# Moving the token-mixing work of a recurrence stage to earlier steps

### What is the reference?

```python
# layer 1 and layer 2 conditioning: an LSTM over 64 time steps, state 64 x 256
a = x_t @ Wx + b + prev_h @ Wh
i, f, o = sigmoid(a[:, :H]), sigmoid(a[:, H:2*H]), sigmoid(a[:, 2*H:3*H])
g = tanh(a[:, 3*H:])
next_c = f * prev_c + i * g
next_h = o * tanh(next_c)
...
# layer 1 feed-forward: token mixing
x_prev = concatenate([zeros, x[:, :-1, :]], axis=1)
xr = mu_r * x + (1.0 - mu_r) * x_prev
xk = mu_k * x + (1.0 - mu_k) * x_prev
r = sigmoid(xr @ W_r.T)
k_act = square(relu(xk @ W_k.T))
out = r * (k_act @ W_v.T)
```

### Which lines change?

All operations stay; their places in the slot change. The difference and the two key mixes of a chunk are computed by VectorE at (3, 1) of the slot that ends the chunk, no longer at (0, 0) of the next slot. On TensorE the product k moves from step 1 to the end of step 0, r from step 2 to the end of step 1, and v from the end of step 2 to behind layer 0's recurrent part of step 2. The operations of ScalarE and VectorE between them move by about one place or one step, and so does the split of the first LSTM's next input (x1) and of the second LSTM's input (x2).

```diff
--- before.py
+++ after.py
@@ -686,8 +686,8 @@
                 for s in range(CT):
                     if st["S1"] is not None:
                         h_part(0, st["S1"], s)
-                    if st["F"] is not None and s in (1, 2):
-                        f_part({1: "k", 2: "r"}[s], st["F"])
+                    if st["F"] is not None and s == 2:
+                        f_part("v", st["F"])
                     if st["S2"] is not None:
                         x_part(1, st["S2"], s)
                         h_part(1, st["S2"], s)
@@ -695,8 +695,8 @@
                         x_part(0, st["S1"], s + 1)
                     elif has_next(st["S1"]):
                         x_part(0, st["S1"] + 1, 0)
-                    if st["F"] is not None and s == 2:
-                        f_part("v", st["F"])
+                    if st["F"] is not None and s in (0, 1):
+                        f_part("kr"[s], st["F"])
                     if isinstance(q, int) and (q, s) == (1, 1):
                         open_banks(pe, 1)
                     early(pe, q, s, router, turn)
@@ -748,26 +748,24 @@
                 st = stages(q)
                 f = st["F"]
                 if f is not None:
-                    if (s, l) == (0, 1):
+                    if (s, l) == (0, 0):
                         mix_high("k", f)
                     if (s, l) == (1, 0):
+                        act.wait_ge(sg("f_done"), 3 * f + F_AT["k"])
+                        act.activation(flat3(kact), bank[1][:], ACT.Relu, scale=s_relu).then_inc(sg("k_relu"), 1)
                         mix_high("r", f)
                     if (s, l) == (1, 1):
-                        act.wait_ge(sg("f_done"), 3 * f + F_AT["k"])
-                        act.activation(flat3(kact), bank[1][:], ACT.Relu, scale=s_relu).then_inc(sg("k_relu"), 1)
-                    if (s, l) == (2, 1):
+                        key_square(f)
+                    if (s, l) == (2, 0):
                         act.wait_ge(sg("f_done"), 3 * f + F_AT["r"])
                         act.activation(flat3(rg), bank[0][:], ACT.Tanh, scale=s_rt).then_inc(sg("r_tanh"), 1)
-                    if (s, l) == (3, 1):
+                    if (s, l) == (3, 0):
                         act.wait_ge(sg("x2_done"), f + 1)
                         x_high(1, f)
-                if (s, l) == (2, 0) and has_next(st["S1"]):
+                if (s, l) == (0, 1) and has_next(st["S1"]):
                     x_high(0, st["S1"] + 1)
 
             def outer(q, s):
-                f = stages(q)["F"]
-                if f is not None and s == 1:
-                    key_square(f)
                 if isinstance(q, int) and q == 0:
                     if s == 0:
                         for j in range(3):
@@ -875,11 +873,7 @@
                 f = stages(q)["F"]
                 if f is None:
                     return
-                if (s, l) == (0, 0):
-                    difference(f)
-                if (s, l) == (0, 1):
-                    mix("r", f, 0)
-                if (s, l) == (3, 0):
+                if (s, l) == (2, 1):
                     gate_v(f)
 
             def outer(q, s, l):
@@ -887,21 +881,24 @@
                 f = st["F"]
                 if f is not None:
                     if (s, l) == (0, 0):
-                        mix("k", f, 0)
-                        mix("k", f, 1)
+                        mix_low("k", f)
                     if (s, l) == (0, 1):
-                        mix_low("k", f)
+                        mix("r", f, 0)
                         mix("r", f, 1)
                     if (s, l) == (1, 0):
                         mix_low("r", f)
-                    if (s, l) == (2, 0):
+                    if (s, l) == (1, 1):
                         key_low(f)
+                    if (s, l) == (2, 1):
+                        residual(f)
                     if (s, l) == (3, 0):
-                        residual(f)
-                    if (s, l) == (3, 1):
                         x_low(1, f)
-                if (s, l) == (2, 1) and has_next(st["S1"]):
+                if (s, l) == (2, 0) and has_next(st["S1"]):
                     x_low(0, st["S1"] + 1)
+                if (s, l) == (3, 1) and st["S1"] is not None:
+                    difference(st["S1"])
+                    mix("k", st["S1"], 0)
+                    mix("k", st["S1"], 1)
                 if isinstance(q, int) and q == 0 and l == 1:
                     if s == 0:
                         bias_tile(dve, 1)
```

### What did one profiled run look like?

One profiled execution on the slowest core, in us unless ns is written; L12 is line 12 of the kernel. 1 busy time (PEld: TensorE's weight loads), 2 busy tenths in 40 slices (PEclk: granted clock), 3 DMA queues, 4 the chain that ended last, 5 costly groups with the idle time before them and its releaser, 6 DMA issues.

```text
span 1046.8 us, 39535 instructions
## 1 busy us (share of the span) xinstructions
PE 894.0 (85%) x16402; PEld 745.5 (71%) x16402; DVE 711.5 (68%) x2187; ACT 616.7 (59%) x1267; POOL 73.6 (7%) x87
## 2 busy tenths in 40 slices
PE   7998689999999999999997957868688888888885
PEld 3443688989988888898886747835476766666663
DVE  2345767676767777767664367766857888888884
ACT  2553656666566655655653462058845677767766
POOL 0000000000000000000000000870001111111110
PEclk9999999999999999999998998979878999999998
DMA  9400000000000000000000050003000000000001
GB/s 339 161 1 1 3 4 4 3 0 0 0 0 0 0 0 0 0 0 0 0 4 2 3 191 2 1 1 121 0 2 1 12 20 10 20 20 10 20 16 35
DMA packets 10496, 26.29 MB, mean 25 GB/s; under 512 B 1088, under 2 KB 7488, under 8 KB 9280
## 3 DMA queue, kind: packets, MB, share of 16 engines
q1 hardware_dynamic: 10432, 25.38, 6.6%
HBM read 21.18 MB, written 4.19 MB: 24 GB/s over the span
## 4 chain that ended last, share of the span: by engine, by line
PE 45%; DVE 24%; ACT 10%; issue 8%; POOL 2%; DMA 1%; ACTq 1%; DVEq 0%; SPq 0%
PE bank L633 22%; PE bank L677 6%; PE bank L1569 3%; PE bank L1520 3%; ACT area_s L715 3%; DVE area_x L1728 2%; PE bank L1067 2%; POOL h L1344 2%; ACT h L1193 2%; PE bank L1134 1%; DVE shi L829 1%; DVE h L826 1%; PE bank L1580 1%; DVE area_x L1785 1%; PE bank L988 1%
## 5 line engine op out<-in xcount | busy, mean ns | idle before, releaser
L633 PE MATMUL bank<-area_x,area_w 128*128 (+1 forms) x6144 | 203.8, 194 | 26.6 <-DVE area_x L804 22.4
L633 PEld LDWEIGHTS bank<-area_x,area_w 128*128 128x128 f16 x6144 | 193.4, 99 | 31.2 <-issue 29.9
L633 PE MATMUL bank<-shi,area_h 128*128 128x64 f16 x4096 | 198.1, 194 | 9.3 <-DVE shi L829 9.3
L715 ACT ACTIVATE area_s<-bank,tiny 128x256 f32<-128x256 f32 x256 | 107.1, 469 | 152.6 <-PE bank L633 152.6
L633 PEld LDWEIGHTS bank<-shi,area_h 128*128 128x128 f16 x4096 | 186.9, 98 | 10.6 <-DVE shi L829 10.0
L633 PE MATMUL bank<-slo,area_h 128*128 128x64 f16 x2048 | 137.5, 193 | 0.0
L633 PEld LDWEIGHTS bank<-slo,area_h 128*128 128x128 f16 x2048 | 125.3, 98 | 0.0
L811 DVE SCALAR_TENSOR_TENSOR area_s<-area_s 128x128 f32<-128x128 f32 x128 | 37.0, 289 | 101.5 <-ACT area_s L715 101.5
L677 PE MATMUL bank<-area_x,area_w 128*128 128x256 f16 x576 | 72.2, 276 | 18.7 <-DVE area_x L854 17.7
L537 ACT COPY bank<-area_x 128x512 f32<-128x512 f32 x128 | 74.0, 579 | 0.0
L677 PEld LDWEIGHTS bank<-area_x,area_w 128*128 128x128 f16 x576 | 53.4, 99 | 26.8 <-DVE area_x L854 19.6
(11 more groups left out here) (245 smaller groups left out, 1709.4 us busy)
## 6 DMA issues: line engine op xcount, KB each, us to landing
h<-in_xt SPq DMA_DIRECT2D x8, 512.0 KB, 12.5
out_xt<-res SPq DMA_DIRECT2D x16, 256.0 KB, 2.5
area_w<-in_wqkv SPq DMA_DIRECT2D x1, 3072.0 KB, 10.2
area_x<-in_low SPq DMA_DIRECT2D x8, 256.0 KB, 11.8
h<-in_wh SPq DMA_DIRECT2D x2, 1024.0 KB, 14.5
h<-in_wx SPq DMA_DIRECT2D x2, 1024.0 KB, 15.6
area_s<-in_wsm SPq DMA_DIRECT2D x2, 768.0 KB, 8.2
area_h<-in_wo SPq DMA_DIRECT2D x1, 1024.0 KB, 11.3
```

Of the source, the lines that this page charges most:

```text
L633: mm = pe.matmul(gbank(l, s)[:, b * N:(b + 1) * N], w[:, k, b * P:(b + 1) * P], src(k), start=False, skip_group_check=True, stop=(last and ...
L715: act.activation(gat[l][:, v, :].rearrange("p b n -> p (b n)"), gbank(l, s)[:, v.start * N:v.stop * N], ACT.Tanh, scale=s_inv[l])\
```

### What were the times without the change?

| | before |
|---|---|
| median of three runs | 1049.44 us (1047.56 to 1049.77) |
| profiled execution, its own time | 1048.62 us |
| span of the profiled execution | 1046.8 us |
| mean granted TensorE clock | 0.961 of full speed |
| TensorE (PE) busy | 894.0 us, 85% |
| VectorE (DVE) busy | 711.5 us, 68% |
| ScalarE (ACT) busy | 616.7 us, 59% |
| between 180 and 560 us: PE, DVE, ACT busy | 344.84, 267.39, 229.38 of 380 us |
| granted clock between 180 and 560 us | 0.99 |

### Did it help?

New time over old: 0.9758, so faster.

The changed kernel takes 1024.37 us (median of four runs, 1020.34 to 1024.79), against 1049.61 us before: 25.2 us less, a ratio of 0.9758 with a 95% interval of 0.9741 to 0.9775. The profiled execution took 1024.79 us.

What follows compares the result with a forecast made beforehand. The prediction took TensorE to set the pace in the wave. Of 2.6 us of waits per slot 1.1 us would stay; 1.5 us over 15 slots save about 22 us, giving 1027 us, range 1013 to 1039.

Steps and rivals of the forecast that it cites:

- The size per slot: TensorE's waits in a wave slot: 2.6 us before, 1.1 us estimated to stay, 1.5 us saved.
- The sum over 15 slots: Whole wave: 1.5 us saved in each of 15 slots, about 22 us in all.
- The wait for the second LSTM's input: TensorE's wait at the slot's end, 1.5 us; input ready about half a step earlier, which should clear it.
- The lag behind the difference and the mixes: VectorE's half step at (3, 1) grows to 3.9 us against TensorE's 3.3, running into k's low part at (0, 0).
- the early input: Second LSTM's input ready about half a step earlier, which should clear TensorE's wait of 1.5 us per slot.
- k's earlier place: Mixes for k made a slot end earlier, but product k also wanted almost a step earlier.
- The floor of 26.4 us per slot: Slot of 29.02 us without TensorE's two waits, about 26.4 us; at most 40.1 us to be had.
- The slower case: Lag behind (3, 1) makes k, r and v each wait 1 us per slot; about 1055 us; slower: chance 0.06.

### Why was the prediction right?

The main cause of the 25.2 us is that TensorE idles less in front of operands whose low part VectorE makes in program order. Before, TensorE waited 22.4 us in all for the second LSTM's input and 17.7 us for a token mix; after, 1.0 and 17.2 us. The twelve ordinary slots of the wave became 18.3 us shorter, 1.52 us each, and in each of them these two waits went from 1.31 + 0.94 = 2.25 us to 0.80 us. The busy time of TensorE, VectorE and ScalarE moved by less than 3 us each. The Trainium skill says in "PSUM — Partial Sum Buffer", section "Engine vs sequencer instructions", that the queues of ScalarE, VectorE and GpSimdE are strict first in, first out, and that matrix products start and complete in program order. The traces fit this, though no run tests the order by itself: with the wait for the second LSTM's input taken away alone, the wait ahead of k grew from 17.7 to 26.0 us.

- **The size per slot: right, in part by luck.** The prediction had 2.6 us of waits per slot, left 1.1 us of them, and so took 1.5 us off. The slot went from 29.02 to 27.51 us, 1.51 us. But an ordinary slot had 2.25 us of waits and kept 0.80 us, so both terms were about 0.3 us too large, and this fell out of their difference. The 1.1 us was an estimate that the prediction did not work out: its lag, 3.9 us of a half step on VectorE against 3.3 us on TensorE, is 0.6 us.
- **The sum over 15 slots: near, by luck.** The forecast of 1027 us is 2.6 us above the measured 1024.37 us. The prediction took 1.5 us from each of 15 slots, 22 us. Twelve slots ran at this pace and gave 18.3 us. The last three gave 11.9 us, where the kernel before had waits of up to 3.8 us and a stretch at half the clock; the first three cost 3.6 us, with two waits for k of 2.6 and 2.7 us; and 2.8 us were lost outside the wave. The prediction had none of these last three terms.
- **The wait for the second LSTM's input would clear.** It did, to a single wait of 1.0 us.
- **The lag behind the difference and the mixes would keep a wait at k.** It did, 0.80 us in an ordinary slot. With the difference moved into the gap in which VectorE waits for the cell's tanh, the slot fell by 0.68 us to 26.83 us, the wait left the ordinary slots, and the kernel took 1016.66 us.
- **What the prediction had too simple: whose gain it is.** It took the early input as the gain and k's earlier place as about neutral, readier but also wanted sooner. The kernel with the key half alone (difference, key mixes, split of k and product k early, all else as before) took 1031.78 us, 18.0 us off; adding the other half (r, v and the splits of both LSTM inputs early) took 7.4 us more off. The whole change with the key half undone took 1040.16 us, 9.7 us off, and the kernel before with only the wait for the input taken away 1037.26 us, 12.5 us off. The key half is the larger one in every comparison: k is wanted 1.6 us earlier and ready about 2.6 us earlier, counted from the start of the second LSTM's part. That k's wait is nearly as long after the change as before is no sign that its half did nothing: with the key half undone, the waits for k add up to 28.6 us.
- **The floor of 26.4 us per slot was too low.** This was the slot without both waits, 29.02 - 2.6 us. It came from mean waits, 1.5 and 1.1 us, which the long ones at the end of the wave (3.8 and 3.6 us) had pulled up. In an ordinary slot the two waits were 1.31 and 0.94 us, which gives 29.02 - 2.25 = 26.8 us; the kernel whose ordinary slots had neither wait measured 26.83 us.
- **The slower case**, in which k, r and v each wait 1 us per slot behind the lag, did not come: in an ordinary slot k alone waits, and v's wait in the whole trace is 2.3 us, once.

What stays open: the kernel with the key half undone came out 4 us above its forecast of 1036 us. In its ordinary slots k waits 1.74 us where 1.3 had been forecast, and VectorE waits 9.7 us in all for the key's square; that the second is the cause of the first was not tested. How much of the 11.9 us at the end of the wave is shorter waiting and how much is the clock was not taken apart.

### What carries over to other kernels?

Where several waits of a pacing engine hang on one in-order helper, compare their sum, not each one: a wait that stays the same size may have been refilled by the one that was removed. Over the six kernels here, the sum of the waits for the second LSTM's input, for the mixes and for v went 41.2, 35.9, 32.8, 26.9, 20.5, 9.9 us, and the time 1049.8, 1040.2, 1037.3, 1031.8, 1024.4, 1016.7 us; the time fell by 2 to 5 us more than the sum. Read the waits of an ordinary slot apart from those at the ends of a wave: means and sums over both hide what each does. For each wait, work out from one common event when the operand is wanted and when it is ready, and move an operation only if the second falls by more than the first. Put helper operations into gaps in which the helper waits anyway (here 0.49 us for a tanh): the same 0.69 us operation cost 0.68 us per slot behind the state and next to nothing ahead of it.

### What did the runs show of the hardware?

TensorE's granted clock stayed at 1.00, its 2.4 GHz level, between 180 and 520 us before and after the change, so the shorter idle times changed nothing there. At the ends of the wave it moved, and the change moved where. Before, TensorE idled 3.81 us up to 551.80 us and 3.62 us up to 559.86 us, and the granted clock was 0.50, the 1.2 GHz level, from 551.8 to 554.3 us and from 560 to 565 us; 48 products of an LSTM step, which take 1.56 us at 1.00, took 2.72 us behind the first of these waits. After, it was 1.00 from 530 to 580 us, where the longest wait is 2.3 us. At the start of the wave, from 120 to 140 us, it is the other way round: 1.00 before and 0.83 after. There the changed kernel had waits of 2.31 and 2.67 us, each followed by a stretch at 0.57 and 0.54, and one of 2.62 us that was followed by 1.00. What decides between these is not shown.
